# Graph layer with residual norm: node tasks one step further behind the edge tasks

**Profiler page.** How to read it: one execution, slowest core, us unless ns; L and a number is a source line. 1 busy time by engine, 2 the same in 40 slices (tenths; PEclk the granted TensorE clock), 3 DMA queues, 4 the chain that set the end, 5 groups by cost and what they waited for, 6 DMA issues and landing times.

```text
span 581.6 us, 17153 instructions
## 1 busy us (share of the span) xinstructions
PE 540.9 (93%) x4589; PEld 521.7 (90%) x4636; DVE 527.7 (91%) x2406; ACT 529.5 (91%) x2504; POOL 374.1 (64%) x396
## 2 busy tenths in 40 slices
PE   3857999999999999999999999999999999999782
PEld 1756999999999999999999999999999999999771
DVE  5862699999999999999999999999999999999997
ACT  0334999999999999999999999999999999999893
POOL 6777777777777777777777777777777767200000
PEclk9997999999999999999999999999999999999996
DMA  5436688888877888888888888888887887765652
GB/s 123 104 91 171 163 225 209 232 217 221 233 208 207 234 214 220 231 209 232 215 221 229 211 218 225 220 219 231 207 236 211 222 228 204 192 177 157 178 156 73
DMA packets 194237, 115.92 MB, mean 199 GB/s; under 512 B 16141, under 2 KB 187606, under 8 KB 194134
## 3 DMA queue, kind: packets, MB, share of 16 engines
q1 hardware_dynamic: 179008, 87.95, 55.2%
q0 software_dynamic: 12544, 25.72, 18.8%
q10 hardware_dynamic: 2582, 1.08, 0.8%
HBM read 75.73 MB, written 38.97 MB: 197 GB/s over the span
## 4 chain that ended last, share of the span: by engine, by line
PE 59%; DVE 20%; ACT 11%; issue 5%; DMA 3%; SPq 1%; DVEq 0%; ACTq 0%
PE ps_u L874 10%; PE ps_u L876 9%; PE ps_z L837 6%; PE ps_z L839 5%; PE ps_e L820 5%; PE ps_z L852 5%; PE ps_x L860 5%; PE ps_h L898 5%; DVE y_stats L1208 5%; PE ps_t L891 4%; DVE out_rows L1253 4%; DVE y L1201 4%; ACT un L651 3%; ACT squares L592 3%; PE ps_e L846 3%
## 5 line engine op out<-in xcount | busy, mean ns | idle before, releaser
L522 POOL DMA_INDIRECT pair_rows<-in_x,gather_idx x384 | 366.2, 954 | 120.3 <-issue 114.4
L874 PE MATMUL ps_u<-u_x_gate,xT 128*128 128x129 f32 x760 | 151.0, 280 | 2.4 <-issue 1.3
L876 PE MATMUL ps_u<-window,onehot 128*128 128x128 f32 x760 | 146.7, 274 | 0.0
L874 PEld LDWEIGHTS ps_u<-u_x_gate,xT 128*128 128x128 f32 x760 | 115.1, 191 | 8.3 <-issue 3.0
L1253 DVE TENSOR_SCALAR out_rows<-y,y_small,y_rstd 128x128 f32<-128x128 f32 x392 | 108.6, 350 | 8.9 <-ACT y_rstd L674 6.4
L876 PEld LDWEIGHTS ps_u<-window,onehot 128*128 128x128 f32 x760 | 115.6, 192 | 0.0
L1201 DVE SCALAR_TENSOR_TENSOR y<-ps_h,gate_small,x_rows 128x128 f32<-128x128 f32 x392 | 110.0, 343 | 5.9 <-PE ps_h L898 1.8
L651 ACT ACTIVATE un<-ps_u,u_rstd 128x128 f32<-128x128 f32 x380 | 113.5, 377 | 0.2
L618 ACT ACTIVATE squares<-ps_u 128x128 f32<-128x128 f32 x380 | 102.2, 279 | 2.2 <-PE ps_u L876 1.1
L1208 DVE BATCH_NORM_STATS2 y_stats<-y 128x6 f32<-128x128 f32 x392 | 84.6, 278 | 0.2
L837 PE MATMUL ps_z<-weights,xsT 128*128 128x128 f32 x392 | 75.7, 275 | 4.3 <-DVE msg_rows L1180 1.9
(11 more groups left out here) (141 smaller groups left out, 998.9 us busy)
## 6 DMA issues: line engine op xcount, KB each, us to landing
x_rows<-in_x SPq DMA_DIRECT2D x98, 256.0 KB, 4.2
out<-out_rows SPq DMA_DIRECT2D x98, 256.0 KB
window<-rows_scratch SPq DMA_DIRECT2D x196, 112.9 KB
rows_scratch<-msg_rows SPq DMA_DIRECT2D x49, 258.0 KB
pair_rows<-in_x,gather_idx POOLq DMA_INDIRECT x384
const_in<-in_constants ACTq DMA_DIRECT2D x1, 570.0 KB, 7.2
rows_scratch<-pad_rows SPq DMA_DIRECT2D x5, 64.5 KB
const_in<-in_constants SPq DMA_DIRECT2D x1, 320.0 KB, 5.0
```

The costliest lines, as they stand in the source:

```text
L522: return nc.gpsimd.indirect_dma_start(rows[:, j * P:(j + 1) * P], None, x, bass.IndirectOffsetOnAxis(ap=offsets, axis=0))
L874: nc.tensor.matmul(u_tile(k, b, j, ROW), tile(xT[b], j), u_x_gate[:], start=True, stop=False, skip_group_check=True)
L876: last = nc.tensor.matmul(u_tile(k, b, j, P), tile(onehot[b], j), window[slot][:, j * ROW:j * ROW + P], start=False, stop=True, skip_group ...
```

**Starting point.**

- median of 3 runs: 582.76 us (581.97 to 585.05)
- the profiled execution: 583.42 us, span 581.6 us
- PE busy, of the span: 540.9 us, 93%
- PE weight loads: 521.7 us, 90%
- DVE busy: 527.7 us, 91%
- ACT busy: 529.5 us, 91%
- POOL busy: 374.1 us, 64%
- starts of two message updates (PE, L852) that follow each other in the chain: 445.88 and 456.53 us
- transposes of edge group 3 (PE, L820, 8 records): 1.91 us from 51.14 us
- copy of transposed rows (ACT, L582): 0.59 us
- two update matmul groups in the chain (PE, L852, 8 records, full clock): 0.89 us each

**Reference program.**

```python
# N, E, H = 50000, 25000, 128; dst is sorted; all float32
src, dst = edge_index[0], edge_index[1]
em = jnp.concatenate([x[src], x[dst]], axis=-1)
em = jax.nn.relu(layer_norm(em @ msg_w + msg_b, msg_g, msg_beta))
em = em * edge_weights[:, None]
msgs = jax.ops.segment_sum(em, dst, num_segments=num_nodes)
counts = jax.ops.segment_sum(jnp.ones((src.shape[0], 1), x.dtype), dst, num_segments=num_nodes)
messages = msgs / (counts + 1e-08) * (counts > 0)
gate = jax.nn.sigmoid(x @ gate_w + gate_b)
h_new = jax.nn.relu(layer_norm(jnp.concatenate([x, messages], axis=-1) @ upd_w + upd_b, upd_g, upd_beta))
x = _layernorm(x + gate * h_new + (1.0 - gate) * x, axis=-1)
```

**Modification.** The node tasks of PE, ACT and DVE, the loads of node rows x and the stores of the output get a lag that is one step larger (loads of x for block 0 two steps). The loads of message rows (`windows`) go from lags 1 and 2 to 2 and 3, and have three pairs of buffers instead of two. The `rows` task of DVE moves from step c to step c+1. The order of tasks within a step changes a little on each engine, and that of the steps after the last edge group more.

```diff
+WINDOWS = 3
-        window = [sb(f"window{s}", [P, T * ROW]) for s in range(4)]
+        window = [sb(f"window{s}", [P, T * ROW]) for s in range(2 * WINDOWS)]
...
             def pair_ready(k, b=1):
-                wait(sp, u_done, k.at(4, 2 * b - 6))
+                wait(sp, u_done, k.at(4, 2 * b + 2 - 4 * WINDOWS))
...
# SyncE, step
-                node(store_out, at, 5, 1)
-                node(windows, at, 2, 1)
-                node(load_x, at, 2, 1)
-                node(store_out, at, 4, 0)
+                node(load_x, at, 3, 0)
+                node(windows, at, 3, 1)
+                node(load_x, at, 3, 1)
+                pair(window_starts, at, 1)
+                node(store_out, at, 6, 1)
+                node(store_out, at, 5, 0)
+                node(windows, at, 2, 0)
                 group_rows(at, 0)
-                node(load_x, at, 1, 0)
-                pair(window_starts, at, 0)
-                node(windows, at, 1, 0)
...
# ScalarE, step: every node lag + 1, and
+                edge(xdT_of, at, 0)
                 edge(xsT_of, at, 0)
-                edge(xdT_of, at, 0)
...
# TensorE, step
-                node(back_transposes, at, 4, 0)
-                node(x_transposes, at, 3, 0)
+                node(x_transposes, at, 4, 0)
+                node(back_transposes, at, 5, 0)
                 edge(dst_transposes, at, 0)
+                edge(src_transposes, at, 0)
                 edge(message_update, at, 1)
-                edge(src_transposes, at, 0)
-                node(first_update, at, 3, 0)
-                node(update_transposes, at, 4, 1)
-                node(other_update, at, 3, 0)
-                node(x_transposes, at, 3, 1)
+                node(first_update, at, 4, 0)
+                node(update_transposes, at, 5, 1)
+                node(other_update, at, 4, 0)
+                node(x_transposes, at, 4, 1)
                 edge(message, at, 0)
-                node(back_transposes, at, 4, 1)
-                node(first_update, at, 3, 1)
-                node(update_transposes, at, 3, 0)
-                node(other_update, at, 3, 1)
+                node(back_transposes, at, 5, 1)
+                node(first_update, at, 4, 1)
+                node(update_transposes, at, 4, 0)
+                node(other_update, at, 4, 1)
                 edge(message_transposes, at, 0)
...
# VectorE, step
-                node(residual, at, 4, 1)
-                edge(z_norm, at, 0)
-                node(y_halves, at, 4, 1)
-                node(result, at, 4, 0)
-                sums(at, 4, 1)
-                node(one_hots, at, 2, 0)
-                edge(rows, at, 0)
-                node(residual, at, 3, 0)
-                node(one_hots, at, 2, 1)
-                node(y_halves, at, 3, 0)
-                sums(at, 3, 0)
-                node(result, at, 4, 1)
+                edge(rows, at, 1)
+                node(residual, at, 5, 0)
+                node(one_hots, at, 4, 1)
+                node(y_halves, at, 5, 0)
+                sums(at, 5, 0)
+                node(result, at, 6, 1)
+                node(residual, at, 5, 1)
+                edge(z_norm, at, 0)
+                node(y_halves, at, 5, 1)
+                node(result, at, 5, 0)
+                sums(at, 5, 1)
+                node(one_hots, at, 3, 0)
...
# every engine: after_last_edge reordered with lags + 1, its leading tasks only from step EG + 1 on; the walk:
# SyncE from 5 steps past the end to 7, ScalarE and TensorE from 5 to 6, VectorE from 4 to 6
```

More of the change, by code:

```diff
@@ L249, in gnn_kernel @@
         x_loaded = [walk_sem(f"x_loaded{s}") for s in range(4)]
-        win_loaded = [walk_sem(f"win_loaded{s}") for s in range(4)]
+        win_loaded = [walk_sem(f"win_loaded{s}") for s in range(2 * WINDOWS)]
         out_stored = [walk_sem(f"out_stored{s}") for s in range(2)]
@@ L403, in load_window @@
             def load_window(k, b, at):
-                slot = 2 * (k.c % 2) + b
+                slot = 2 * (k.c % WINDOWS) + b
                 for i in range(2):
@@ L459, in step @@
                     return
-                node(store_out, at, 5, 1)
-                node(windows, at, 2, 1)
-                node(load_x, at, 2, 1)
-                node(store_out, at, 4, 0)
+                node(load_x, at, 3, 0)
[5 more added lines that the diff above has]
+                node(windows, at, 2, 0)
                 group_rows(at, 0)
-                node(load_x, at, 1, 0)
-                pair(window_starts, at, 0)
-                node(windows, at, 1, 0)
             def after_last_edge(at, windows):
                 if at.c > EG:
-                    node(load_x, at, 2, 0)
-                node(store_out, at, 5, 1)
+                    node(windows, at, 4, 1)
                 if at.c > EG:
-                    node(windows, at, 2, 0)
-                node(load_x, at, 2, 1)
-                node(store_out, at, 4, 0)
+                    node(store_out, at, 7, 1)
                 if at.c > EG:
-                    pair(window_starts, at, 1)
-                node(windows, at, 2, 1)
+                    node(windows, at, 3, 0)
+                if at.c > EG:
+                    pair(window_starts, at, 2)
+                if at.c > EG:
+                    node(load_x, at, 4, 1)
+                if at.c > EG:
+                    node(store_out, at, 6, 0)
+                node(load_x, at, 3, 0)
             def sum_by_node():
@@ L511, in _ @@
                 store_rows(Step(1))
-                walk(lambda at: step(at, node_rows), 5)
+                walk(lambda at: step(at, node_rows), 7)
             with sp.Else():
-                walk(step, 5)
+                walk(step, 7)
             for s in range(2):
@@ L695, in step @@
                     return
[L696 to L700, removed]
-                edge(xsT_of, at, 0)
-                edge(xdT_of, at, 0)
[L703 to L712, removed]
+                node(u_rstd_of, at, 5, 1)
+                node(xT_of, at, 4, 0)
+                node(first_norms, at, 5, 1)
+                node(y_ln_of, at, 6, 1)
+                node(other_norms, at, 5, 1)
+                edge(xdT_of, at, 0)
+                edge(xsT_of, at, 0)
@@ L713, in step @@
+                node(first_squares, at, 4, 0)
+                node(hT_of, at, 5, 1)
+                node(other_squares, at, 4, 0)
+                node(xT_of, at, 4, 1)
+                node(u_ln_of, at, 4, 0)
+                node(gates, at, 4, 0)
+                node(u_rstd_of, at, 4, 0)
+                node(y_rstd_of, at, 6, 1)
+                node(first_norms, at, 4, 0)
+                node(other_norms, at, 4, 0)
                 edge(z_squares, at, 0)
-                node(y_ln_of, at, 4, 0)
+                node(y_ln_of, at, 5, 0)
@@ L715, in step @@
                 edge(z_ln_of, at, 0)
-                node(y_rstd_of, at, 4, 0)
+                node(y_rstd_of, at, 5, 0)
                 edge(z_rstd_of, at, 0)
-                node(first_squares, at, 3, 1)
-                node(hT_of, at, 3, 0)
-                node(other_squares, at, 3, 1)
+                node(first_squares, at, 4, 1)
+                node(hT_of, at, 4, 0)
+                node(other_squares, at, 4, 1)
                 edge(emT_of, at, 0)
-                node(u_ln_of, at, 3, 1)
@@ L723, in step @@
-                node(gates, at, 3, 1)
+                node(u_ln_of, at, 4, 1)
+                node(gates, at, 4, 1)
             def after_last_edge(at):
                 if at.c > EG:
-                    node(first_squares, at, 4, 1)
+                    node(y_ln_of, at, 6, 0)
                 if at.c > EG:
-                    node(hT_of, at, 4, 0)
+                    node(u_rstd_of, at, 5, 0)
                 if at.c > EG:
-                    node(gates, at, 4, 1)
-                node(xT_of, at, 3, 0)
+                    node(y_rstd_of, at, 6, 0)
@@ L733, in after_last_edge @@
                 if at.c > EG:
-                    node(other_squares, at, 4, 1)
+                    node(first_norms, at, 5, 0)
                 if at.c > EG:
[L736 to L752, removed]
+                    node(other_norms, at, 5, 0)
+                if at.c > EG:
+                    node(first_squares, at, 5, 1)
@@ new lines, in after_last_edge @@
+                if at.c > EG:
+                    node(other_squares, at, 5, 1)
+                if at.c > EG:
+                    node(hT_of, at, 5, 0)
+                if at.c > EG:
+                    node(u_ln_of, at, 5, 1)
+                node(xT_of, at, 4, 0)
+                if at.c > EG:
+                    node(gates, at, 5, 1)
+                node(u_rstd_of, at, 5, 1)
+                node(first_norms, at, 5, 1)
+                node(other_norms, at, 5, 1)
+                node(y_ln_of, at, 6, 1)
@@ L759, in _ @@
             act.wait_ge(params_ready, 1)
-            for s in range(4):
+            for s in range(2 * WINDOWS):
```

(66 more changed lines are left out.)

**Estimate beforehand.** With TensorE and ScalarE almost fully busy in the middle, only the ends were to count: +5.8 at the start, -1.7 and +0.5 at the end, +4.6 us on 582.8, so 587.4 us, range 582.5 to 592.5.

**Outcome.** The kernel now needs 0.96% more time.

The changed kernel takes 588.24 us (median of 7 runs, 587.23 to 590.1) against 582.35 us (7 runs) of the kernel before; the ratio is 1.0096, 95% interval 1.0071 to 1.0121. The profiled execution of it has a span of 587.0 us, against 581.6 us before. Ratios are taken without runs that are over 1.5% above the fastest of their kernel, so one can differ from the ratio of the medians.

A forecast was written before the change was run, and what follows sets the result against it.

The forecast's parts named there:

- the steps in the middle: Between 200 and 400 us TensorE is busy 199.0 and ScalarE 199.7 of 200 us, so a looser order wins nothing.
- The late start of the node stream: At the start, the first node update would start near 58.7 instead of 52.85 us, 5.8 us later.
- The step that failed: Step 3 at the start: group 3 alone, without node work, from 49.2 us to near 57.5 us.
- the chain of the norm: In step 3, from the end of group 3's matmuls to the end of emT: 4.2 us.
- 1.2 us of TensorE's work: Group 4's transposes and the update ahead of the first node update, from near 57.5 to near 58.7 us.
- the 58.7 us of the forecast: Forecast start of the first node update, against 52.85 us in the kernel before.
- The end: One node pair moves from a 10.64 us step to a node-only step of 8.97 us, giving back 1.7 us.
- the updates that have to wait for the norms of the block before: Updates of the extra node-only pair at the end, not among the last three pairs: estimated cost 0.5 us.
- The strongest way to the other side: Hidden PE waits: more distance and the third buffer pair shorten 45 steps by 0.15 us each, 6.8 us, giving 580.6 us.

**Why the forecast of 587.4 us was right, and where its terms were off.**

**The main cause is the extra lag.** With the lag alone, in the old orders and with the third pair of buffers, the kernel takes 590.43 us, 1.35% more than before; with the third pair alone it takes 581.63 us. With the orders new, going from the old lag to the new one moves the ratio from 0.9977 to 1.0096, 1.2% more; these two kernels differ in SyncE's order too, but the comparison in the old orders doesn't. The forecast held that the steps in the middle have nothing to win, and that one step more of distance is paid at the two ends: a step with an edge group but without node work at the start, and a node pair without an edge group at the end. That is what the traces show: behind the last message update the span grows from 40.2 to 48.7 us, about the length of one node-only pair, while the edge stream, which ran ahead, is only 3.1 us earlier there (538.28 against 541.38 us). 8.5 - 3.1 = 5.4 us is the whole difference of the spans, 587.0 - 581.6.

**The late start of the node stream was sized too small.** The forecast had it 5.8 us late; the first node update came at 62.16 instead of 52.85 us, 9.3 us late. The step that failed is the one that took group 3 to run alone at nearly full speed, with nothing behind its chain but 1.2 us of TensorE's work. (Its terms, the end of group 2 at 49.2 us and then transposes, copies, matmuls and the chain of the norm, 1.9 + 0.6 + 1.9 + 4.2 us, also add up to 57.8 and not to the 57.5 us that it went on with.) Three things lay in the way. First, the granted clock was 0.50 of full from 45 to 54 us, and the matmuls of group 3 took 4.0 us where 1.9 had been written. Second, the clock rose to full around the gap of 2.44 us, in which TensorE waited for the norm of group 3, and was at 0.50 again from 59 to 61 us, so the transposes of group 4 and the update of group 3 took 3.1 us, where 1.2 had been allowed. Third, those transposes began only at 59.08 us, when the gathers of group 4 had landed, although the transposed messages of group 3 (emT), the end of the forecast's chain, were ready at 59.0 us. With idle matmuls in the gaps of TensorE the clock stays at full speed from 53 to 61 us, TensorE waits 1.10 us for the gathers, and the first node update starts at 60.7 us. So the clock costs about 1.5 us at this place, and with gathers that land at 59 us no speed of TensorE alone would have brought the 58.7 us of the forecast. The Trainium skill, "TensorE: Matmul & The Clock Gate", Part 1, says that the low rate is the default state and that activity releases it; the run with filler matmuls agrees, its pairs of records falling from 0.63 to 0.39 us at 52.5 us. A lone step doesn't always meet the low clock: with the lag alone, in the old orders, the matmuls of group 3 ran at full clock (0.38 us a pair at 50.56 us) after TensorE had stood idle for 1.21 us, and the node stream was still 6.7 us late. What decides the level there isn't shown.

**The end was sized well.** The forecast gave back 1.7 us for a step that takes 8.97 instead of 10.64 us, less 0.5 us for the updates that have to wait for the norms of the block before: 1.2 us. The first node-only step took 9.31 us and was 10.64 - 9.31 = 1.3 us shorter than a full one, with waits of 1.07 and 0.92 us of TensorE for the norms in the shared PSUM tile. In the old orders this pair took 10.10 us.

**Gains in between were left out.** Message updates followed each other every 10.63 us in the changed kernel (92.44 to 528.24 us, 41 steps) instead of every 10.67 us (93.65 to 530.94 us, 41 steps): 0.037 us a step, 1.7 us in 45 steps. From the first node update to the residual of the second block of pair 45 it is 548.88 - 52.85 = 496.0 us before and 554.08 - 62.16 = 491.9 us after, 4.1 us less. Of these, 1.3 us are the pair that moved and 1.7 us the faster steps; 1.1 us are not attributed. From there to the end it is 32.7 us before and 32.9 us after: the two node-only steps that took 8.62 us instead of 8.97 us gave 0.7 us, and the last pairs took it back. The sum by measured terms is +9.3 - 4.1 + 0.2 = +5.4 us, the difference of the spans. The forecast had +5.8 - 1.2 = +4.6 us. It came within a microsecond because the 3.5 us missing at the start were nearly made up by 2.9 us of gains in between that it did not count. That is luck, and so are 0.4 us more of it: the forecast started from 582.8 us, and the median of more runs of the kernel before is 582.35 us.

**The strongest way to the other side did not hold.** It was that hidden waits of TensorE could give 0.15 us a step, 6.8 us in all, as 92 matmul records of 0.111 us make only 10.2 us of a step. The steps gave 0.037 us each. Part of the gap was not a wait: the trace of the kernel before has 3775 matmul records in 41 steps, that of the kernel with the third pair of buffers alone, whose step is the same, 3816, one more a step, and there TensorE is busy 436.54 of 437.13 us. This is the busy time over 41 whole steps, from one message update to another (stretch, its length, then busy PE, PEld, DVE, ACT, POOL, clock, DMA), first of the kernel before, then of the changed one:

```profile
93.65:530.94 437.29, 434.82 (x3775) 426.44 (x3815) 418.11 (x1929) 436.41 (x2094) 305.41 (x321) 1.00 0.82 218
```

```profile
92.44:528.24 435.80, 433.66 (x3774) 429.00 (x3814) 419.37 (x1928) 435.77 (x2092) 329.97 (x323) 1.00 0.81 218
```

These are the same 41 steps of the kernel with the third pair alone, and of the changed kernel with TensorE kept busy at the start:

```profile
92.41:529.54 437.13, 436.54 (x3816) 426.40 (x3814) 418.16 (x1929) 435.58 (x2093) 305.75 (x323) 1.00 0.82 218
```

```profile
91.36:526.98 435.62, 435.46 (x3815) 428.98 (x3814) 419.32 (x1928) 435.07 (x2092) 330.68 (x325) 1.00 0.81 218
```

The length of the steps repeats within 0.2 us, the idle time of ScalarE doesn't: 0.88 and 1.55 us in the old steps, 0.03 and 0.55 us in the new ones. So all that can be said is that ScalarE had 0.9 to 1.6 us to give, and the steps gave 1.5 us. Nor is one engine the limit: followed back from the end, the chain of work between 100 and 520 us runs mostly over TensorE in the kernel before (ps_u alone 12.5% and 11.4%), mostly over ScalarE in the changed kernel (squares 20.8%, un 18.6%), and half over the gathers of GpSimd (50.0%) in the changed kernel with TensorE kept busy. The Trainium skill, "Perfetto Trace Analysis", Identifying the Most-Contended Engine, says that occupancy tells for ScalarE how near it is to its limit, and that matmul busy time doesn't for TensorE; the trace agrees for ScalarE in size, with at most 1.55 us idle against 1.49 us won.

**The third pair of buffers does nothing by itself** (581.63 against 582.29 us, interval of the ratio 0.9976 to 1.0005), as no engine waited for a window buffer: between 62 and 530 us of the kernel before SyncE waits for VectorE and for stored message rows, never for TensorE, which frees these buffers. The larger lag of the window loads took nearly all of SyncE's waits for stored rows away, 39.2 us before and 0.4 us after in this stretch, and the steps gained 1.5 us, so most of these waits had held nobody else.

What stays open: the new orders at the old lag, with the old order on SyncE, kept the step at 10.67 us, with 1.0 us of waits of ScalarE behind late x rows between 62 and 530 us, and the new lag in the old orders made it 10.70 us. A SyncE order that loads x earlier was not tried with the former, so whether the 1.7 us of the steps need the lag at all isn't settled. Which of the changed orders wins them isn't either. Nor is the gain of 0.2% of the new orders at the old lag far from nothing, since its interval ends at 0.9998.

**What to carry to other kernels.**

A larger lag between two streams of a software pipeline costs once, at both ends: the time of the step that runs alone with one stream at the start, plus the time of the other stream's step at the end, less one full step. It is worth that only if the steps in the middle show waits that it can remove, and the idle time of the busiest engines there says how large that can be: here ScalarE was idle for 0.9 to 1.6 us in 437 us, the change won 1.49 us there, and the part behind the last edge group grew by 8.5 us. When a lone step at the start is costed, take the durations of records at the clock granted there, and look when the next inputs land. And when lags are changed, look at the order on the queue that issues the transfers: a load that needs nothing, behind one that waits for a store just made, cost over 9% here (640.3 us; with SyncE's old order put back 581.99 us).

**What the runs showed of the hardware.**

- VectorE starts an instruction that waits by semaphore for the one right ahead of it about 0.11 us later than one that needs nothing of it. In the node-only steps of the kernel before y_stats stands right behind the four instructions of y, and starts 1.15 us after the first of them; in the changed kernel the output rows of another block stand there and start 1.04 us after it. The first two lines are of the kernel before, the others of the changed kernel (VectorE's timeline):

```profile
561.29 1.12 DVE L1201 SCALAR_TENSOR_TENSOR y<-ps_h,gate_small,x_rows 128x128 f32<-128x128 f32 x4
562.44 0.87 DVE L1208 BATCH_NORM_STATS2 y_stats<-y 128x6 f32<-128x128 f32 x4
```

```profile
562.70 1.12 DVE L1212 SCALAR_TENSOR_TENSOR y<-ps_h,gate_small,x_rows 128x128 f32<-128x128 f32 x4
563.74 1.12 DVE L1264 TENSOR_SCALAR out_rows<-y,y_small,y_rstd 128x128 f32<-128x128 f32 x4
564.76 0.87 DVE L1219 BATCH_NORM_STATS2 y_stats<-y 128x6 f32<-128x128 f32 x4
```

  Two such places in a pair of blocks make 0.22 of the 0.35 us by which the later node-only steps became shorter.
- GpSimd issues a gather of 128 rows about every 1.25 us while it has a free buffer (0.94 us busy, 0.30 us idle), 10.0 us for a group of eight, just under the 10.63 us of a step. When the rows land is another matter. The last gather of group 4 was issued at 53.11 us in the changed kernel and at 53.15 us in the kernel with the lag alone; the transposes that waited for it began at 59.08 and at 56.70 us, 6.0 and 3.5 us later (GpSimd's timelines, first the changed kernel):

```profile
53.11 0.94 POOL L526 DMA_INDIRECT pair_rows<-in_x,gather_idx  x1 [0.30 <-issue]
```

```profile
53.15 0.94 POOL L523 DMA_INDIRECT pair_rows<-in_x,gather_idx  x1 [0.30 <-issue]
```

  From 54 to 56 us the busy share of the DMA engines was 1.05 in the former and 0.88 in the latter. Which transfer held the gathers back isn't shown.
